# Graph network kernel, first graph convolution: four output row tiles in SBUF where there were two

**Profiler page.** How to read it: one execution, slowest core, us unless ns; L and a number is a source line. 1 busy time by engine, 2 the same in 40 slices (tenths; PEclk the granted TensorE clock), 3 DMA queues, 4 the chain that set the end, 5 groups by cost and what they waited for, 6 DMA issues and landing times.

```text
span 3643.6 us, 49487 instructions
## 1 busy us (share of the span) xinstructions
PE 2217.7 (61%) x9074; PEld 1044.0 (29%) x9074; DVE 2672.1 (73%) x6191; ACT 1297.8 (36%) x2406; POOL 2554.5 (70%) x2508
## 2 busy tenths in 40 slices
PE   5971115656565666546455455555678878788777
PEld 1210112222222333222222222222244444344443
DVE  7997778777766777768676776677677777777775
ACT  0003444333332333324443443444343334333333
POOL 4777777777766777768665655664377777777776
PEclk9995555666666666656787877888665666656665
DMA  1117864444444545434555555555322222222221
GB/s 40 25 24 249 289 220 125 127 127 121 127 114 75 79 78 76 79 77 99 109 107 107 109 103 106 113 102 102 90 63 61 61 60 60 58 59 60 56 55 21
DMA packets 359958, 347.58 MB, mean 95 GB/s; under 512 B 163898, under 2 KB 246125, under 8 KB 359880
## 3 DMA queue, kind: packets, MB, share of 16 engines
q1 hardware_dynamic: 284614, 272.64, 23.7%
q0 software_dynamic: 75264, 74.16, 18.9%
q10 hardware_dynamic: 2, 0.00, 0.0%
HBM read 194.66 MB, written 155.75 MB: 96 GB/s over the span
## 4 chain that ended last, share of the span: by engine, by line
POOL 25%; issue 18%; DVE 11%; DMA 6%; PE 5%; SPq 3%; ACT 2%; DVEq 1%; POOLq 0%; ACTq 0%
POOL GF L556 18%; POOL out L630 7%; DMA out<-OB 4%; SPq L502 2%; PE bank L1565 1%; PE bank L1557 1%; SPq L508 1%; DVE HN L1270 1%; DVE HS L1242 1%; DMA GF<-ag,eidx 1%; DVE lnn L1262 1%; DVE X1S L1215 1%; DVE lns L1236 1%; DVE X1S L1212 1%; ACT HTN L751 1%
## 5 line engine op out<-in xcount | busy, mean ns | idle before, releaser
L556 POOL DMA_INDIRECT GF<-e,eidx x784 | 768.0, 980 | 271.4 <-issue 225.5
L556 POOL DMA_INDIRECT GF<-ag,eidx x392 | 384.2, 980 | 176.3 <-issue 118.6
L556 POOL DMA_INDIRECT XD<-in_x,gidx x392 | 394.0, 1005 | 157.3 <-issue 124.1
L630 POOL DMA_INDIRECT out<-XD,sidx x392 | 412.9, 1053 | 129.2 <-issue 115.7
L556 POOL DMA_INDIRECT GF<-xx,gidx x392 | 404.8, 1033 | 119.5 <-issue 118.9
L1580 PE MATMUL bank<-ident,OT 128*128 128x128 f32 x392 | 85.1, 357 | 375.1 <-issue 300.0
L1277 DVE TENSOR_TENSOR OB<-bank,X 128x512 f32<-128x512 f32 x98 | 67.8, 692 | 218.0 <-DMA out<-OB 215.3
L1423 PE MATMUL bank<-ohc,ohp 128*128 128x392 bf16 x784 | 196.2, 337 | 27.4 <-DVE ohc L902 23.3
L1439 PE MATMUL bank<-ident,HP 128*128 128x128 f32 x196 | 54.7, 435 | 253.5 <-DVE HP L961 253.5
L1677 PE MATMUL bank<-HTD,gw 128*64 128x512 f32 x196 | 189.1, 1068 | 0.0
L1675 PE MATMUL bank<-HT,gw 128*64 128x512 f32 x196 | 189.1, 1067 | 0.0
(11 more groups left out here) (264 smaller groups left out, 6160.8 us busy)
## 6 DMA issues: line engine op xcount, KB each, us to landing
xx<-xxt SPq DMA_DIRECT2D x98, 272.0 KB, 4.4
e<-MT SPq DMA_DIRECT2D x196, 128.0 KB
xt<-in_x SPq DMA_DIRECT2D x97, 256.0 KB, 4.8
X<-in_x SPq DMA_DIRECT2D x97, 256.0 KB, 3.4
out<-OB SPq DMA_DIRECT2D x97, 256.0 KB, 3.6
hdp<-HDT SPq DMA_DIRECT2D x49, 256.0 KB, 3.1
xs<-GF SPq DMA_DIRECT2D x49, 256.0 KB, 3.1
m1p<-M SPq DMA_DIRECT2D x49, 256.0 KB
```

What stands on the lines that cost most here:

```text
L556: pool.indirect_dma_start(out=dest, out_offset=None, in_=table[:, :], in_offset=bass.IndirectOffsetOnAxis(ap=index, axis=0)).then_inc(land ...
L630: pool.indirect_dma_start(out=out[:, :], out_offset=bass.IndirectOffsetOnAxis(ap=sidx[:, NG - 1 - m, k:k + 1], axis=0), in_=XD[:, NG - 1 - ...
```

**Old kernel.**

| what | value |
|---|---|
| time, median of 2 runs | 3640.35 us (3639.03 to 3641.67) |
| the profiled execution | 3645.27 us, span 3643.6 us |
| busy share of the span | TensorE 61%, VectorE 73%, ScalarE 36%, GpSimd 70% |
| VectorE writes of OB (L1277) | 98, first at 1658.8, last at 2586.1 us; 67.8 us busy |
| VectorE idle ahead of them | 218.0 us, of it 215.3 us (48 waits) for the stores out<-OB |
| stretch 2100 to 2200 us of `gcn1` | VectorE 67.60 us busy, GpSimd 60.41, TensorE 52.42, ScalarE 43.14, DMA share 0.54 |

**Task.**

```python
def reference(x, src, dst, ...):
    h = jnp.maximum(_layernorm(x, axis=-1), 0.0)
    x = x + _L0_gnn_ref(h, ...)     # edge_conv, batchnorm, edge_conv, batchnorm; segment_max over dst
    h = jnp.maximum(_layernorm(x, axis=-1), 0.0)
    x = x + _L1_gnn_ref(h, ...)     # gcn_conv 64->128, relu, gcn_conv 128->64, relu
    return x

def gcn_conv(x, src, dst, deg_inv_sqrt, W, b):
    h = x @ W
    norm = deg_inv_sqrt[src] * deg_inv_sqrt[dst]
    msg = h[src] * norm[:, None]
    out = jax.ops.segment_sum(msg, dst, num_segments=x.shape[0])
    return out + b
```

**Change tried.** OB has four tiles in place of two, and the store of a tile has one of four semaphores (`node_stored`) in place of one of two; VectorE waits for the store four tiles back. The order of the transfers in SyncE's program is the same. Two semaphores are saved elsewhere: XD comes in five chunks of other sizes in place of six, and the chain of the node means counts on the semaphore of the degrees.

```diff
--- before.py
+++ after.py
@@ -32,7 +32,7 @@
 NQ = NG // 2
 XT = 3
 DEG_STEP = 38
-XD_CHUNKS = (18, 14, 9, 5, 2, 1)
+XD_CHUNKS = (20, 16, 9, 3, 1)
 assert CH * P >= NG * K and PAD > N and NG % 4 == 2 and HB * 4 <= 2048
 assert NQ % 4 == 1 and sum(XD_CHUNKS) == NQ and XT * NQ >= ND
 
@@ -176,7 +176,7 @@
                     many(4, "FLG", [P, 2, K], BF16), tile("carg", [P, 1]), tile("c2m", [P, 2]),
                     many(8, "X1", [P, R, C]), many(2, "xcn", [P, R, C]), tile("sqn", [P, R, C]),
                     tile("HN", [P, R, C]), many(2, "lnn", [P, 5, R]), many(2, "ZTN", [P, GE]),
-                    many(2, "HTN", [P, 2, GE]), many(2, "OT", [P, GE]), many(2, "OB", [P, R, C]))
+                    many(2, "HTN", [P, 2, GE]), many(2, "OT", [P, GE]), many(4, "OB", [P, R, C]))
 
         (XSL, X1S, xcs, sqs, HS, lns, TG, MG, MTG, FLG, carg, c2m, X1, xcn, sqn, HN, lnn, ZTN, HTN,
          OT, OB) = phase(tiles_gcn1)
@@ -245,10 +245,10 @@
         def s_nrm_at(n, part):
             return 4 * n + {"ssq": 1, "rstd": 2, "factor": 3, "hs": 4}[part]
 
-        s_cell, s_fl, s_T, s_TS, s_scan, s_car, s_mT, s_mt, s_tg = sems(
+        s_cell, s_fl, s_T, s_TS, s_scan, s_car, s_mT, s_mt = sems(
             "g1_cells", "g1_flags", "g1_turned", "g1_turned_copied", "g1_scanned", "g1_carried", "g1_result_turned",
-            "g1_result_copied", "node_means")
-        s_nl, s_nw = slots("node_loaded", 8), slots("node_stored", 2)
+            "g1_result_copied")
+        s_nl, s_nw = slots("node_loaded", 8), slots("node_stored", 4)
         s_n1, s_nrow, s_nnrm, s_nsq, s_nfin = sems(
             "node_x1", "node_centred", "node_normal_step", "node_deviation", "node_final")
         s_nT, s_nTS, s_hm, s_hr, s_gm, s_ot, s_oT = sems(
@@ -509,14 +509,15 @@
                         for half in range(2):
                             t, x = tile_at(m, i, half, 0)
                             sp.wait_ge(s_nfin, t + 1)
-                            rows_dram, rows_here = rows_of(t, x % 2, out_g, OB, out_last)
-                            sp.dma_start(rows_dram, rows_here).then_inc(s_nw[x % 2], 16)
+                            rows_dram, rows_here = rows_of(t, x % 4, out_g, OB, out_last)
+                            sp.dma_start(rows_dram, rows_here).then_inc(s_nw[x % 4], 16)
 
                 pairs(sp, step, 4)
                 for s in range(2):
                     sp.wait_ge(s_hw[s], 32 * last_round(s, 2, NQ))
                     sp.wait_ge(s_aw[s], 32 * last_round(s, 2, NQ))
-                    sp.wait_ge(s_nw[s], 16 * last_round(s, 2))
+                for s in range(4):
+                    sp.wait_ge(s_nw[s], 16 * last_round(s))
 
             def gcn2():
                 def step(n, j, rounds):
@@ -1270,10 +1271,10 @@
                 dve.scalar_tensor_tensor(HN[:, :, :], xcn[s][:, :, :], 0.0, wide(lnn[s][:, 4, :]), ALU.max, ALU.mult).then_inc(s_nnrm, 1)
 
             def node_result(t, x):
-                s = x % 2
+                s = x % 4
                 dve.wait_ge(s_oT, t + 1)
-                if not (isinstance(t, int) and t < 2):
-                    dve.wait_ge(s_nw[s], 8 * (t - s))
+                if not (isinstance(t, int) and t < 4):
+                    dve.wait_ge(s_nw[s], 4 * (t - s))
                 dve.tensor_tensor(OB[s][:, :, :], pR[:, :].rearrange("p (r c) -> p r c", c=C), X1[x][:, :, :], ALU.add).then_inc(s_nfin, 1)
 
             def node_centre(t, x):
@@ -1282,12 +1283,12 @@
                 dve.tensor_tensor(xcn[x % 2][:, :, :], X1[x][:, :, :], wide(cell(xsum, t, slice(None))), ALU.subtract).then_inc(s_nrow, 1)
 
 
-            dve.tensor_reduce(c2m[:, 0:1], bnrow[:, 1:2, :], AX, ALU.add).then_inc(s_tg, 1)
-            dve.wait_ge(s_tg, 1)
-            dve.tensor_scalar(c2m[:, 1:2], c2m[:, 0:1], 1.0 / C, None, ALU.mult).then_inc(s_tg, 1)
-            dve.wait_ge(s_tg, 2)
-            dve.tensor_scalar(xsum[:, :, :], xsum[:, :, :], 1.0 / C, c2m[:, 1:2], ALU.mult, ALU.add).then_inc(s_tg, 1)
-            dve.wait_ge(s_tg, 3)
+            dve.tensor_reduce(c2m[:, 0:1], bnrow[:, 1:2, :], AX, ALU.add).then_inc(s_dg, 1)
+            dve.wait_ge(s_dg, 16)
+            dve.tensor_scalar(c2m[:, 1:2], c2m[:, 0:1], 1.0 / C, None, ALU.mult).then_inc(s_dg, 1)
+            dve.wait_ge(s_dg, 17)
+            dve.tensor_scalar(xsum[:, :, :], xsum[:, :, :], 1.0 / C, c2m[:, 1:2], ALU.mult, ALU.add).then_inc(s_dg, 1)
+            dve.wait_ge(s_dg, 18)
 
             def gcn1(n, j, rounds):
                 for half in range(2):
```

**Estimate beforehand.** VectorE was taken to set the pace in the first graph convolution, stopped once a round by a store of OB. Sum: 3640 - 215 (waits) + 30 (given back) + 3 (setup) = 3458 us, range 3420 to 3515.

**Effect.** New time over old: 0.9587, so faster.

With four tiles of OB the kernel takes 3487.78 us (3476.23 and 3499.34) against 3640.35: a ratio of 0.9587, 95% interval 0.9507 to 0.9667. Timed again, four times beside other kernels, it took 3487.55 us (3475.81 to 3496.38), ratio 0.9577 (0.955 to 0.9604). The profiled execution took 3476.23 us, with a span of 3474.5; most of its lines are one number higher than those of the kernel before.

What follows compares the result with a forecast made beforehand.

Steps and rivals of the forecast that it cites:

- the wait for the store of OB: First graph convolution: VectorE waits each round for a late-started store, 215.3 us in 48 waits; four tiles remove it.
- what comes back: First graph convolution: gatherings and VectorE's work overlap and slow slightly, rounds of 15.3 to 16 us; 30 of 215 returned.
- GpSimd as the next limit: First graph convolution: GpSimd comes next, working 14.1 us of a 19.5 us round, just under VectorE's 15.25.
- The room read from one round: First graph convolution: VectorE needs 15.25 us from OB's write to its round's end, nearly all work; round took 19 to 20.
- Setup: In setup, pair 20 needs 36 pairs gathered, at 416 us, with VectorE there at 408 or later; costs 0 to 10, counted 3.
- The rival: First graph convolution: late loads make GpSimd's shifts hold VectorE 4.5 us a round, plus setup's 10: 3652 us; no separate chance.

**Why the prediction was right, and where steps missed.**

The forecast was 3458 us, 3420 to 3515, faster by over 2% with a chance of 0.92; measured were 3487.78 us, 30 us more than the forecast and inside its range.

**The cause of the gain: the wait for the store of OB.** It was said that VectorE stops once a round because SyncE starts the store late, behind those of hss and ag, and that a tile written a round earlier has long landed. That is what happened: 48 waits with 215.3 us in all became none, and the first to the last write of OB take 765.5 us where they took 927.3. That the place of the store in SyncE's order made the wait was shown apart: with two tiles as before, and the stores of OB started right behind the loads of X1, the waits were gone too and the kernel took 3509.14 us.

**The term that was mis-sized: what comes back.** The sum took back 30 us of the 215; the profiled execution shows 53. A round was forecast at 15.3 to 16 us, and over the phase's 48.5 rounds that stands for 30 to 64 us back: the sum used the low end of its own range. Measured were 15.8 us over the whole phase and 16.25 between 1650 and 2300 us. The reason given was that GpSimd's gatherings and VectorE's work overlap more and both get slightly slower. Both did: in this phase a gathering went from 1004 to 1038 ns, an addition of GpSimd on X1 from 1316 to 1397 ns. But what filled the round was on VectorE: holds behind GpSimd's additions (97.2 us in the phase, 51.7 before) and the wait for sqn, the squares that ScalarE makes for the layer norm (47.0 us, 33.8 before), together 3 of the 15.8 us. That the mean round fell into the range is in part luck, as neither was named.

**The step that failed: GpSimd as the next limit.** It was said that what comes next behind the store is GpSimd, with 14.1 us of work a round. With four tiles it still waited 54.6 us for its loads, and something else held the round. The trace alone charges most of the 53 us to the holds, and as the whole account that reading fell. With GpSimd's additions replaced by fills that read no SBUF, HN, the normalized tile, fell from 1046 to 692 ns and the kernel still took 3506.58 us, because the wait for sqn grew to 3.5 us a round. The granted clock of TensorE was lower in that run, so what the holds cost at an unchanged clock is not shown. With nothing changed but ScalarE's order, the squares ahead of HTN (ScalarE's step on the result of TensorE's layer 1), the wait for sqn was gone, the holds were less, and the kernel took 3389.38 us. So the limit behind the store's wait was ScalarE's order: VectorE's sum waits for squares whose data are ready, and which stand in line behind HTN and so behind TensorE's layer 1. GpSimd sets the pace only after that, at 14.1 us a round. The mean of a group told where the time was spent, not what would be gained without it.

**TensorE's clock and the length of that line.** Layer 1 takes 1.13 us at the higher level (2.4 GHz) and 2.08 us at the lower (1.2 GHz), and the granted clock between 1650 and 2300 us was 0.83 in the fastest profiled run with four tiles and 0.63 with the fills. The Trainium skill, "TensorE: Matmul & The Clock Gate", Part 1, states the same two levels, 1.2 and 2.4 GHz. The two first runs agree with a longer line at a lower clock: 3476.23 us at a granted clock of 0.701 over the span, 3499.34 us at 0.673. With the squares ahead of HTN the four times lie within 3.5 us of each other. What lowered the clock when the additions were taken away was not tried and stays open.

**The room read from one round.** The 15.25 us that VectorE takes from the write of OB that had waited to the end of its round were called nearly all work. They held a wait of 1.17 us for sqn and a product held at 0.69 us that else takes 0.17 (start us, us, [idle before]; kernel before):

```profile
2025.75 0.69 DVE L1262 TENSOR_REDUCE lnn<-sqn 128x8 f32<-128x512 f32 x1 [1.17 <-ACT sqn L736]
...
2028.33 0.69 DVE L1236 TENSOR_TENSOR lns<-lns,diss 128x8 f32<-128x8 f32 x1 [0.35 <-DVE lns L1233]
```

Both are small here, and both are what grew.

**Setup.** Larger first chunks were put at 3 us, 0 to 10. VectorE's last step on XD starts at 578.0 us where it started at 576.5, 1.5 us later; its first starts 1.5 us later too, so no cost of the chunks themselves is seen.

**The rival.** Loads queued behind the stores were to hold VectorE by the same 4.5 us a round, for 3652 us (its own terms, 3640 and 10, give 3650). GpSimd's waits for loads fell instead, from 195.4 to 54.6 us between 1650 and 2430 us; that rival has nothing for it.

**To carry to other kernels.**

When a wait that ends a round is removed, list the other waits inside the round, the short ones too, and ask what each hangs on: the next limit is often an operation that is ready but stands in line behind one that isn't, and moving one line of an engine's program may be worth much: here 98 us. Before adding buffers against a store's wait, look at where the store stands in its queue's order: here starting it earlier with two tiles gained six sevenths of what four tiles gained. And a long operation in the profile is a cost only if the round gets shorter without it; here the holds were removed whole with no gain, at a lower granted clock, and with 19 us of gain once the other limit was gone.

**What the runs showed of the hardware that was not expected.**

With four tiles, 72 of the 78 operations of VectorE on two tiles in SBUF that started inside an addition of GpSimd on SBUF stood still until it was over, and where three additions followed each other they stood still through all three: 3.61 us for a product of 128x8 that else takes 0.17 us. The sums of sqn, with one input, and the writes of OB, with one of two inputs in PSUM, were not held: 664 to 689 and 656 to 692 ns. With fills in place of the additions one of 294 HN took 753 ns and no other over 695. The Trainium skill, "SBUF — State Buffer", section "Who interferes with whom", says that a VectorE instruction with two SBUF inputs contends with a GpSimd instruction that reads SBUF, and not with one that only writes it; the trace agrees, with a mean of 1046 ns against 692 for HN.

The granted clock of TensorE was 0.83 between 1650 and 2300 us with four tiles and 0.63 when GpSimd's work was changed and TensorE's program was not. It was 0.89 there when ScalarE's squares were moved ahead as well, and the rounds went faster.
